# Second attention of a two-layer transformer kernel: order of sums, shift and normalisation, maxima in PSUM, variances over eight batches

## Chip, cores and metric

One core of one Trainium2 chip. The metric is the device time of one execution in microseconds (us), the median of the runs. The engines are TensorE (PE, with its weight loads as PEld), VectorE (DVE), ScalarE (ACT), GpSimd (POOL) and SyncE (SP, which only starts DMAs here).

## What is computed

The input x has 32 batches of 128 tokens with 128 features in fp32. Four blocks follow each other, each added to x: an attention over a context, a mixture of 8 experts (top 2) with a shared expert, a second attention over the same context, and a feed-forward block with 4-bit quantised operands. The change touches the second attention alone:

```python
q = (layernorm(x) @ Wq.T)   -> 16 heads of 8
k, v = ctx @ Wk.T, ctx @ Wv.T
scores = q k / sqrt(8)
attn = softmax(scores, axis=1)      # over the heads, not over the keys
x = x + (attn v) @ Wo.T
```

The softmax runs over the 16 heads: for each pair of query and key the kernel needs the maximum over the heads, the exponentials, their sum over the heads and its reciprocal.

## The kernel before

The second attention is a pipeline over batches, written out by hand: each engine runs a function `step_c(i, u)` for i = 0, 1, 2, ..., in which each call works on an earlier batch i-1 to i-6 (u is the slot in rings of four, `RING`). Engines meet by semaphores only; within an engine the order is that of the calls.

For batch b, the work goes round as follows.

- POOL gathers the two expert outputs of each token from DRAM (`gather`, two indirect DMAs, L457), ACT weighs them (`weigh_experts`, L655), and POOL adds them to x (`add_experts`, two adds, L465). For the first five batches VectorE does the last two (`first_residual`).
- VectorE takes the statistics (`residual_stats`, L1353). After every fourth batch, `rstd_steps` turns four batches' statistics into 1/std with three Newton iterations, 16 dependent instructions on 4 columns (L1366 to L1384). `normalise1` writes xn (L1394). TensorE transposes xn (L946), ACT copies it out, TensorE projects q, k and v (`project1`, L967 to L969), and ACT copies the three out of PSUM (L664, L665, L667). TensorE may transpose the next xn only when V is copied (`s1_v`), as all of them share the bank `ps_in`.
- POOL spreads q over four slots with a mask (`spread1`, L475); TensorE makes the scores in two halves of the queries (`scores1`, L959) into the four banks of `ps_tr`. They stand as key x (head, query).
- VectorE takes the negated maximum over the heads of each half (`max_heads`, L1408) into `head_max`, and `split_max` splits it into a bf16 part shift_hi (L1416) and the rest shift_lo (L1418). TensorE adds both to the scores in PSUM by matmuls with an identity (`shift1`, L975); ACT takes the exponentials of each half into `weights1` (`exponent1`, L674).
- VectorE adds heads 0 to 7 and 8 to 15 (`half_sums`, L1399, 128x1024) into `pair_sum`; TensorE sums the eight that are left with an identity (`sums1`, L1000); VectorE inverts (`invert_sums`, L1404) into `head_sum`.
- Both VectorE (48 of 128 queries, `BY_VECTOR`, L1423) and POOL (80 of 128, L482) multiply `weights1` by it (`normalise_heads`), both waiting for the reciprocals.
- TensorE multiplies by v (`values1`, L991), ACT copies the result (`copy_oT`, L681), TensorE multiplies by Wo (`output1`, L1007), and VectorE adds to x and takes statistics (`add_output1`, L1429, L1431).

In step i the calls stand in this order. TensorE: first quarter of the scores of i-2, transposition of xn i-1, the rest of the scores, projections i-1, values i-5, shift i-2, sums i-3, output i-5. VectorE: maxima and split i-2, half_sums i-3, its normalisation i-4, xn i, add_output1 i-6, statistics i+4, Newton block if i is 3 modulo 4, reciprocals i-3. ACT: copies of xnT, q, k, V of i-1, copy of the attention output i-5, weighing i+5, exponentials i-2. POOL: its normalisation i-4, spread i-1, adds i+5, gather i+9 (two batches a step for i under 4).

## Times and profile before

| | us |
|---|---|
| median of 3 runs | 1069.96 |
| the runs | 1069.96, 1066.52, 1069.99 |
| profiled execution, whole | 1066.73 |
| its span in the profile | 1064.9 |

| engine | busy us | share of the span |
|---|---|---|
| TensorE matmul | 890.0 | 84% |
| VectorE | 798.6 | 75% |
| ScalarE | 504.1 | 47% |
| GpSimd | 451.1 | 42% |

The second attention takes the stretch from about 599 to 938 us of the span. The page gives shares over four stages with different limits, so it is read only to find the stage; the rest is read from the stage's own timeline. In a row of the timeline, the first number is the start, the second the duration, and what stands in brackets is how long the engine had sat idle and for whom. Several like instructions in a row are merged (x8).

### The profile page before, as it was taken

What the parts mean: (1) busy time and instruction counts of PE and PEld (TensorE: products, weight loads), DVE (VectorE), ACT (ScalarE), POOL (GpSimd) and SP (SyncE); (2) the same over time, 40 slices, a digit from 0 to 9 for tenths busy, and PEclk for the clock granted to TensorE, in tenths of its full rate; (3) what the DMA queues carried; (4) which work ended last, traced back from release to release, by engine and by line L of the source; (5) the groups of instructions that cost most, each with busy time, mean ns of one, the idle gap of its engine ahead of it and who ended that gap; (6) DMA issues with size and microseconds to landing.
All of it is one profiled execution on the core that took longest, in us unless ns stands there. A gap on an engine that the chain in (4) does not pass through costs nothing.

```text
span 1064.9 us, 23340 instructions
## 1 busy us (share of the span) xinstructions
PE 890.0 (84%) x7015; PEld 613.4 (58%) x7016; DVE 798.6 (75%) x1715; ACT 504.1 (47%) x1401; POOL 451.1 (42%) x408
## 2 busy tenths in 40 slices
PE   3999999997866999999997478788788888737776
PEld 2677777775543566666665246556555555525554
DVE  4799999997657475545443578889888887879997
ACT  3677777774326444444444133334334233236553
POOL 2221221220001633232321777878778544456664
PEclk9999999999775899999999589999999999969999
DMA  3000000070200111111111110000000000000000
GB/s 126 11 12 8 10 10 7 10 277 7 79 1 11 33 43 40 44 39 42 42 40 39 47 30 22 18 20 20 20 20 18 5 7 1 1 1 15 20 20 25
DMA packets 36513, 33.03 MB, mean 31 GB/s; under 512 B 6557, under 2 KB 33181, under 8 KB 36213
## 3 DMA queue, kind: packets, MB, share of 16 engines
q1 hardware_dynamic: 32117, 23.57, 6.9%
q0 software_dynamic: 4352, 8.92, 3.0%
q8 instruction: 22, 0.36, 0.1%
q14 instruction: 22, 0.18, 0.1%
HBM read 23.56 MB, written 8.91 MB: 30 GB/s over the span
## 4 chain that ended last, share of the span: by engine, by line
PE 64%; DVE 24%; issue 6%; ACT 3%; POOL 2%; DMA 1%; DVEq 1%; ACTq 0%; POOLq 0%
PE ps_tr L890 12%; DVE head_max L1408 6%; PE ps_out L905 6%; PE ps_tr L765 6%; PE ps_tr L975 5%; PE ps_nat L1000 4%; PE ps_nat L776 4%; PE ps_tr L959 3%; PE ps_tr L1051 3%; PE ps_nat L898 3%; PE ps_out L786 3%; PE ps_tr L769 3%; DVE shift_hi L1416 3%; PE ps_out L1059 1%; PE ps_tr L841 1%
## 5 line engine op out<-in xcount | busy, mean ns | idle before, releaser
L561 ACT ACTIVATE probs<-ps_tr,neg_max 128x128 f32<-128x128 f32 x512 | 139.3, 387 | 58.6 <-DVE neg_max L1143 44.5
L443 POOL DMA_INDIRECT xg<-tok_z,slot_tok x72 | 70.4, 977 | 213.3 <-PE ps_in L881 136.5
L890 PE MATMUL ps_tr<-gate_up,xgT 128*128 x288 | 139.5, 608 | 2.1 <-ACT xgT L613 2.1
L482 POOL TENSOR_TENSOR gate_up<-gate_up,head_sum 128x1280 f32<-128x1280 f32 x32 | 94.2, 2943 | 81.1 <-DVE head_sum L1404 81.1
L415 POOL TENSOR_TENSOR slotted<-kT,slot_mask 128x512 f32<-128x512 f32 x32 | 33.3, 1042 | 195.3 <-ACT kT L548 195.3
L1319 DVE COPY y_tile<-ps_out 128x128 f32<-128x128 f32 x72 | 21.0, 292 | 102.1 <-PE ps_out L905 102.1
L1143 DVE TENSOR_REDUCE neg_max<-ps_tr 128x4 f32<-128x512 f32 x128 | 82.1, 682 | 19.2 <-PE ps_tr L769 19.0
L1408 DVE TENSOR_REDUCE head_max<-ps_tr 128x64 f32<-128x1024 f32 x64 | 75.0, 1212 | 26.4 <-PE ps_tr L959 26.3
L613 ACT ACTIVATE xgT<-ps_in,beta,gamma 128x128 f32<-128x128 f32 x72 | 32.9, 457 | 128.9 <-PE ps_in L881 128.9
L674 ACT ACTIVATE gate_up<-ps_tr 128x1024 f32<-128x1024 f32 x64 | 62.9, 1022 | 64.4 <-PE ps_tr L975 64.4
L975 PE MATMUL ps_tr<-shift_hi,identb 128*128 128x512 bf16 x128 | 42.7, 419 | 51.7 <-DVE shift_lo L1418 51.7
L1149 DVE COPY probs<-ps_nat 128x512 f32<-128x512 f32 x128 | 82.2, 683 | 4.7 <-PE ps_out L786 3.4
L765 PE MATMUL ps_tr<-slotted,qT 32*128 32x256 f32 x512 | 75.8, 415 | 2.5 <-POOL slotted L415 2.0
L905 PE MATMUL ps_out<-down,k_space 128*128 x576 | 76.4, 276 | 0.7 <-DVE y_tile L1319 0.6
L959 PE MATMUL ps_tr<-slotted,kT 32*128 32x256 f32 x512 | 69.6, 436 | 5.1 <-POOL slotted L475 1.5
L776 PE MATMUL ps_nat<-ident,probs 128*128 128x128 f32 x512 | 72.4, 275 | 1.5 <-DVE probs L1149 1.5
L890 PEld LDWEIGHTS ps_tr<-gate_up,xgT 128*128 128x128 f32 x288 | 50.2, 195 | 40.2 <-issue 40.2
L1000 PEld LDWEIGHTS ps_nat<-down,ident 128*128 128x128 f32 x512 | 67.2, 204 | 7.2 <-issue 1.9
L905 PEld LDWEIGHTS ps_out<-down,k_space 128*128 128x128 f32 x576 | 70.0, 192 | 1.1 <-issue 1.1
L1051 PE MATMUL ps_tr<-w_guT,probs 128*128 128x352 f32 x128 | 47.7, 496 | 23.5 <-ACT probs L717 20.8
L1000 PE MATMUL ps_nat<-down,ident 128*128 128x128 f32 x512 | 66.5, 286 | 0.9 <-DVE down L1399 0.9
L776 PEld LDWEIGHTS ps_nat<-ident,probs 128*128 128x128 f32 x512 | 60.6, 143 | 10.7 <-ACT probs L561 1.2
(219 smaller groups left out, 2019.2 us busy)
## 6 DMA issues: line engine op xcount, KB each, us to landing
sorted_y<-y_tile SPq DMA_DIRECT2D x72, 64.0 KB, 1.5
ctxT<-ctxT_dram SPq DMA_DIRECT2D x64, 64.0 KB, 1.8
gate_up<-gate_up_dram SPq DMA_DIRECT2D x1, 4096.0 KB
x_res<-x_dram SPq DMA_DIRECT2D x4, 512.0 KB, 5.8
down<-down_dram SPq DMA_DIRECT2D x1, 2048.0 KB
tok_z<-zn SPq DMA_DIRECT2D x8, 256.0 KB, 2.6
out_dram<-down SPq DMA_DIRECT2D x32, 64.0 KB, 1.6
xg<-tok_z,slot_tok POOLq DMA_INDIRECT x72, 2.5
```

The lines of the kernel that those rows point to most:

```text
L482: pool.tensor_tensor(part, part, head_sum[:, u % 2:u % 2 + 1, BY_VECTOR:].broadcast_to([P, H, P - BY_VECTOR]), ALU.mult).then_inc(s1_norm_ ...
L561: ins = act.activation(probs_nat[:, s, j, :], ps_tr[:, s, j * P:(j + 1) * P], ACT.Exp, bias=neg_max[:, u % 2, 4 * s + j:4 * s + j + 1])
L765: pe.matmul(ps_tr[:, j, n * 256:(n + 1) * 256], qT[32 * j:32 * j + 32, u, :], slotted[32 * j:32 * j + 32, u, 2 * n:2 * n + 2, :], start=(n ...
L776: mm = pe.transpose(ps_nat[:, s % 2, j * P:(j + 1) * P], probs_nat[:, s, j, :], ident[:])
L890: pe.matmul(ps_tr[:, 2 * (u % 2) + half, :], xgT[:, u, :], gate_up[:, bass.ds(e, 1), half * F:(half + 1) * F].rearrange("p a f -> p (a f)" ...
L905: mm = pe.matmul(ps_out[:, 0, 0:128], hidT[:, u % 2, c, :], down[:, bass.ds(e, 1), c, :].rearrange("p a d -> p (a d)"), start=(c == 0), st ...
L959: mm = pe.matmul(ps_tr[:, 2 * half + n, pair * 256:pair * 256 + 256], kT[32 * j:32 * j + 32, u, :], slotted[32 * j:32 * j + 32, u, :, half ...
L975: mm = pe.matmul(ps_tr[:, n, :], identb[:], part[:, u % 2:u % 2 + 1, half * HALF:(half + 1) * HALF].broadcast_to([P, 8, HALF]), start=Fals ...
L1000: mm = pe.matmul(ps_nat[:, 0, 0:P], ident[:], pair_sum[:, n, :], start=(n == 0), stop=(n == 7), skip_group_check=True)
L1143: dve.tensor_reduce(neg_max[:, u % 2, 4 * s:4 * s + 4], ps_tr[:, s, :].rearrange("p (j k) -> p j k", j=4), AX.X, ALU.max, negate=True).the ...
L1149: dve.tensor_copy(probsT[:, s, :, :], ps_nat[:, s % 2, :].rearrange("p (j q) -> p j q", j=4)).then_inc(s_pT, 1)
L1408: dve.tensor_reduce(head_max[:, half, :], ps_tr[:, 2 * half:2 * half + 2, :].rearrange("p n (g q) -> p q (n g)", q=HALF), AX.X, ALU.max, n ...
```

## The change

The order of the calls changes on all engines, and with it some buffers.

- TensorE: `sums1` works on batch i-4 in place of i-3 and stands between the projections and the shift; behind the shift come `output1` of i-6 (was i-5) and, last, the values of i-5.
- VectorE: after maxima, split and half_sums come xn i, the statistics, the Newton block if due, the reciprocals of i-4, its share of the normalisation of i-4, and add_output1. `step_c` is fully unrolled on VectorE.
- POOL: its share of the normalisation works on i-5 (was i-4) and waits for VectorE's share of the same batch (`s1_norm_v`), no longer for the reciprocals. Gathers run 12 batches ahead and stand ahead of the adds, which run 9 batches ahead (two batches a step in steps 1 to 4).
- ACT: the copy of the attention output (i-6) comes first in a step, and the copy of V (`copy_v1`) last, behind the exponentials.
- `head_max` lies in PSUM, in the second bank of `ps_nat`, beside the output's columns; the SBUF tile goes away. `pair_sum` has two buffers.
- Statistics are kept for eight batches (`NEWTON_ROWS`), and a Newton block works on eight columns: for batches 4 to 7, 8 to 15, 16 to 23 and 24 to 31.

```diff
+NEWTON_ROWS = 2 * RING
+STATS_AHEAD = 2 * RING
...
+def residual_batches(i):
+    if i == 0:
+        return [LEAD]
+    return [b for b in ([2 * i + 4, 2 * i + 5] if i < 5 else [i + STATS_AHEAD + 1]) if b < B]
+def gather_batches(i):
+    first = {0: [5, 6, 7], 1: [8, 9], 2: [10, 11], 3: [12, 13], 4: [14, 15], 5: [16, 17]}
+    return first[i] if i in first else [b for b in [i + 12] if b < B]
...
-        stats_ring = sb("stats_ring", [P, RING, 6])
+        stats_ring = sb("stats_ring", [P, NEWTON_ROWS, 6])
...
-        pair_sum = down[:, :, :, :].rearrange("p e c d -> p (e c d)")[:, 2048:3072].rearrange("p (h q) -> p h q", q=P)
+        pair_sum = down[:, :, :, :].rearrange("p e c d -> p (e c d)")[:, 2048:4096].rearrange("p (r h q) -> p r h q", r=2, q=P)
...
-        head_max = sb("head_max", [P, 2, HALF])
...
             def normalise_heads(b, u):
-                pool.wait_ge(s1_recip, b + 1)
+                pool.wait_ge(s1_norm_v, b + 1)
...
             def step_c(i, u):
-                if 4 <= i <= B + 3:
-                    normalise_heads(i - 4, u)
+                if 5 <= i <= B + 4:
+                    normalise_heads(i - 5, (u - 5) % RING)
                 if 1 <= i <= B:
                     spread1(i - 1, (u - 1) % RING)
...
-                if i < RING:
-                    gather(LEAD + 2 * i)
-                    gather(LEAD + 2 * i + 1)
-                if i + LEAD < B:
-                    add_experts(i + LEAD)
-                if RING <= i and i + LEAD + RING < B:
-                    gather(LEAD + RING + i)
...
-            for i in range(B + 4):
+                for b in gather_batches(i):
+                    gather(b)
+                for b in residual_batches(i):
+                    add_experts(b)
...
+            for i in range(B + 5):
...
+            def copy_v1(b, u):
                 wait_past(act, s1_pv, b - RING + 1)
                 act.copy(v1[:, u, :, V_AT:V_AT + DH],
                          ps_in[:, 0, 384:512].rearrange("p (h d) -> p h d", h=H)).then_inc(s1_v, 1)
...
             def step_c(i, u):
+                if not known(i) or 6 <= i <= B + 5:
+                    copy_oT(i - 6, (u - 6) % RING)
+                if not known(i):
+                    weigh_experts(i + STATS_AHEAD + 1, (u + STATS_AHEAD + 1) % RING)
                 if not known(i) or 1 <= i <= B:
                     copy_xnT1(i - 1, (u - 1) % RING)
                     project1(i - 1, (u - 1) % RING)
-                if not known(i) or 5 <= i <= B + 4:
-                    copy_oT(i - 5, (u - 5) % RING)
-                if not known(i) or i + LEAD < B:
-                    weigh_experts(i + LEAD, (u + LEAD) % RING)
+                if known(i):
+                    for b in residual_batches(i):
+                        weigh_experts(b, b % RING)
                 for half in range(2):
                     if not known(i) or 2 <= i <= B + 1:
                         exponent1(i - 2, (u - 2) % RING, half)
-            pipelined(act, step_c, B, 7, LEAD)
+                if not known(i) or 1 <= i <= B:
+                    copy_v1(i - 1, (u - 1) % RING)
+            pipelined(act, step_c, B, 7, STATS_AHEAD + 1)
...
-                    mm = pe.matmul(ps_nat[:, 0, 0:P], ident[:], pair_sum[:, n, :],
+                    mm = pe.matmul(ps_nat[:, 0, 0:P], ident[:], pair_sum[:, u % 2, n, :],
...
-                scores_now, sums_now = not known(i) or 2 <= i <= B + 1, not known(i) or 3 <= i <= B + 2
+                scores_now, sums_now = not known(i) or 2 <= i <= B + 1, not known(i) or 4 <= i <= B + 3
                 values_now = not known(i) or 5 <= i <= B + 4
...
                 if not known(i) or 1 <= i <= B:
                     project1(i - 1, (u - 1) % RING)
+                if sums_now:
+                    sums1(i - 4, u)
+                if scores_now:
+                    shift1(i - 2, (u - 2) % RING, 0)
+                    shift1(i - 2, (u - 2) % RING, 1)
+                if not known(i) or 6 <= i <= B + 5:
+                    output1(i - 6, (u - 6) % RING)
                 if values_now:
                     values1_ready(i - 5)
                     values1(i - 5, (u - 5) % RING, range(H))
-                if scores_now:
-                    shift1(i - 2, (u - 2) % RING, 0)
-                    shift1(i - 2, (u - 2) % RING, 1)
-                if sums_now:
-                    sums1(i - 3, (u - 3) % RING)
-                if values_now:
-                    output1(i - 5, (u - 5) % RING)
...
-                wait_past(dve, s1_xn, b - RING + 1)
-                dve.bn_stats(stats_ring[:, u, :],
+                wait_past(dve, s1_xn, b - NEWTON_ROWS + 1)
+                dve.bn_stats(stats_ring[:, b % NEWTON_ROWS, :],
...
+            group_end = {FIRST - 1: (0, FIRST), RING - 1: (FIRST, RING), 2 * RING - 1: (RING, 2 * RING)}
+            for first in range(NEWTON_ROWS, B, NEWTON_ROWS):
+                group_end[first + NEWTON_ROWS - 1] = (first, first + NEWTON_ROWS)
...
-                wait_past(dve, s1_sum, b)
-                dve.tensor_tensor(pair_sum, weights1[:, u, 0:8, :], weights1[:, u, 8:16, :], ALU.add).then_inc(s1_half, 1)
+                wait_past(dve, s1_sum, b - 1)
+                dve.tensor_tensor(pair_sum[:, u % 2, :, :], weights1[:, u, 0:8, :], weights1[:, u, 8:16, :], ALU.add).then_inc(s1_half, 1)
...
+            head_max = ps_nat[:, 1, P:2 * P].rearrange("p (a q) -> p a q", a=2)
...
-                both = head_max[:].rearrange("p a q -> p (a q)")
+                both = ps_nat[:, 1, P:2 * P]
...
             def step_c(i, u):
-                sums_now = not known(i) or 3 <= i <= B + 2
                 if not known(i) or 2 <= i <= B + 1:
                     max_heads(i - 2, 0)
                     max_heads(i - 2, 1)
                     split_max(i - 2, (u - 2) % RING)
-                if sums_now:
+                if 3 <= i <= B + 2:
                     half_sums(i - 3, (u - 3) % RING)
-                if not known(i) or 4 <= i <= B + 3:
+                if FIRST <= i < B:
+                    normalise1(i, u)
+                for b in residual_batches(i - 1) if i >= 1 else ():
+                    residual_stats(b)
+                for b in residual_batches(i - 1) if i >= 1 else ():
+                    if b in group_end:
+                        rstd_steps(b)
+                if 4 <= i <= B + 3:
+                    invert_sums(i - 4, u)
                     normalise_heads(i - 4, u)
-                if not known(i) or FIRST <= i < B:
-                    normalise1(i, u)
-                if not known(i) or 6 <= i <= B + 5:
+                if 6 <= i <= B + 5:
                     add_output1(i - 6, (u - 6) % RING)
-                if not known(i) or i + RING < B:
-                    residual_stats(i + RING, u)
-                    if u == RING - 1:
-                        rstd_steps(NEWTON_SEM // RING * (i + 1) + NEWTON_SEM, slice(0, RING), i + 1 + RING)
-                if sums_now:
...
+            for b in range(LEAD):
+                first_residual(b)
+                residual_stats(b)
+                if b in group_end:
...
+            for i in range(B + 7):
```

## Rows read from the trace of the kernel before

**Rows 1.** Chain of work that ended last, 665 to 905 us, shares by engine and line.
```profile
by line: DVE head_max L1408 21.6%; PE ps_tr L975 17.9%; PE ps_nat L1000 14.8%; PE ps_tr L959 9.6%; DVE shift_hi L1416 8.6%; issue 7.7%; DVE shift_lo L1418 4.3%; DVE gate_up L1423 2.4%; PE ps_in L946 1.9%; PE ps_nat L1007 1.7%; DVE nt L1382 
```

**Rows 2.** Timeline, casts to shift_hi: start us, us, engine, line, operation [idle before].
```profile
656.75 1.04 DVE L1416 CAST shift_hi<-head_max 128x128 bf16<-128x128 f32 x1
...
750.06 0.69 DVE L1416 CAST shift_hi<-head_max 128x128 bf16<-128x128 f32 x1
...
761.41 0.92 DVE L1416 CAST shift_hi<-head_max 128x128 bf16<-128x128 f32 x1
...
770.58 0.92 DVE L1416 CAST shift_hi<-head_max 128x128 bf16<-128x128 f32 x1
...
791.09 0.69 DVE L1416 CAST shift_hi<-head_max 128x128 bf16<-128x128 f32 x1
...
919.90 0.23 DVE L1416 CAST shift_hi<-head_max 128x128 bf16<-128x128 f32 x1
```

**Rows 3.** Timeline of one plain step, weight loads and matmuls of TensorE.
```profile
801.63 1.08 PE L991 MATMUL ps_out<-gate_up,v 128*32 128x128 f32 x32
...
803.75 0.12 PEld L975 LDWEIGHTS ps_tr<-shift_hi,identb 128*128 128x128 bf16 x2 [1.30 <-DVE shift_lo L1418]
...
805.49 1.95 PE L1000 MATMUL ps_nat<-down,ident 128*128 128x128 f32 x16
...
807.59 0.70 PE L959 MATMUL ps_tr<-slotted,kT 32*128 32x256 f32 x4
```

**Rows 4.** Timeline of the same step, VectorE.
```profile
800.05 2.36 DVE L1408 TENSOR_REDUCE head_max<-ps_tr 128x64 f32<-128x1024 f32 x2 [0.80 <-PE ps_tr L959]
...
802.45 0.92 DVE L1416 CAST shift_hi<-head_max 128x128 bf16<-128x128 f32 x1
...
803.61 1.51 DVE L1399 TENSOR_TENSOR down<-gate_up 128x1024 f32<-128x1024 f32 x1
...
805.04 1.21 DVE L1423 TENSOR_TENSOR gate_up<-gate_up,head_sum 128x768 f32<-128x768 f32 x1
...
807.47 0.96 DVE L1404 RECIPROCAL head_sum<-ps_nat 128x128 f32<-128x128 f32 x1
...
809.23 2.36 DVE L1408 TENSOR_REDUCE head_max<-ps_tr 128x64 f32<-128x1024 f32 x2 [0.80 <-PE ps_tr L959]
```

**Rows 5.** Timeline, VectorE: first of 16 Newton instructions, and what follows the last.
```profile
743.55 0.17 DVE L1366 TENSOR_TENSOR nt<-stats_ring 128x4 f32<-128x4 f32 x1
...
746.75 0.96 DVE L1404 RECIPROCAL head_sum<-ps_nat 128x128 f32<-128x128 f32 x1
```

**Rows 6.** Timeline, TensorE: the shift behind a Newton block.
```profile
751.87 0.61 PE L975 MATMUL ps_tr<-shift_hi,identb 128*128 128x512 bf16 x2 [3.77 <-DVE shift_lo L1418]
```

**Rows 7.** Two windows: stretch, us, five engines' busy us (xcount), PEclk, DMA share, GB/s.
```profile
751.80:757.00 5.20, 5.13 (x24) 3.44 (x25) 3.58 (x7) 2.05 (x2) 4.04 (x4) 0.67 0.04 13
...
803.70:808.20 4.50, 4.45 (x30) 3.17 (x30) 4.32 (x7) 2.04 (x3) 3.90 (x4) 1.00 0.06 15
```

**Rows 8.** Lines of VectorE, whole stage: count, duration in ns min/median/max, starts, forms.
```profile
L1399 DVE TENSOR_TENSOR down<-gate_up x32: 1162/1346/1518, 617.4 to 925.1; 128x1024 f32<-128x1024 f32 x32
L1423 DVE TENSOR_TENSOR gate_up<-gate_up,head_sum x32: 945/1205/3647, 629.7 to 931.2; 128x768 f32<-128x768 f32 x32
L1429 DVE TENSOR_TENSOR x_res<-x_res,ps_nat x32: 273/276/289, 651.4 to 937.2; 128x128 f32<-128x128 f32 x16, 128x128 f32 x16
```

**Rows 9.** Timeline of the plain step of rows 4, POOL.
```profile
803.59 0.45 POOL L465 TENSOR_TENSOR x_res<-x_res,zn 128x128 f32<-128x128 f32 x1 [0.30 <-ACT zn L655]
...
804.18 1.25 POOL L465 TENSOR_TENSOR x_res<-x_res,y 128x128 f32<-128x128 f32 x1
...
805.59 1.52 POOL L457 DMA_INDIRECT zn<-sorted_y,rows_i  x1
...
808.51 2.89 POOL L482 TENSOR_TENSOR gate_up<-gate_up,head_sum 128x1280 f32<-128x1280 f32 x1 [0.16 <-DVE head_sum L1404]
```

**Rows 10.** Timeline, POOL: the first spread of the stage.
```profile
601.30 1.04 POOL L475 TENSOR_TENSOR slotted<-qT,slot_mask 128x512 f32<-128x512 f32 x1 [0.87 <-ACT qT L664]
```

32 lines of the change are left out of this document (14 added, 18 removed).

## The prediction

> **What bounds the kernel now.** I read the chain of work that ended last first, over the second attention alone. It alternates between VectorE (the two maxima, the cast to shift_hi, shift_lo) and TensorE (shifts L975, sums L1000, scores L959) [rows 1]. So in each step TensorE waits for VectorE and VectorE then waits for TensorE. Next I took the start of the cast to shift_hi as the clock of a step; in step i it belongs to batch i-2. Of 32 casts six stand in [rows 2]. A plain step lasts 770.58 - 761.41 = 9.17 us. Two steps in every four last 11.35 us (761.41 - 750.06), so four steps take 791.09 - 750.06 = 41.03 us, or 10.26 each. The last cast (step 33) starts at 919.90.
>
> Within a plain step, TensorE waits 1.30 us for shift_lo and is otherwise at work [rows 3]. Its own work is therefore 9.17 - 1.30 = **7.9 us**. VectorE [rows 4] takes 2.40 from the first maximum (800.05) to the cast; half_sums (803.61), its share of the normalisation (805.04), xn, the add and two statistics fill 3.86 up to the reciprocals (807.47), which take 0.96. With 0.5 for cast and shift_lo on their own that is 7.7 us, waits for POOL included.
>
> The long steps come from the Newton steps for the variances. They run from 743.55 to 746.75, 3.2 us for 16 tiny instructions [rows 5]. VectorE is then late, TensorE waits 3.77 us for shift_lo [rows 6], and the stretch behind has a granted clock of 0.67, part of it at the lower level of 1.2 GHz, against 1.00 behind a wait of 1.3 us [rows 7]. One Newton block thus costs 41.03 - 4 x 9.17 = 4.35 us.
>
> VectorE and POOL also hold each other up. The cast takes 0.23 us in the last step and 0.69 to 1.04 elsewhere [rows 2], while a VectorE operation of the same size with one input in PSUM (L1429) is never over 0.29; half_sums (L1399) goes from 1.16 to 1.52, and VectorE's share of the normalisation (L1423) from 0.95 to 3.65, almost the length of POOL's share (2.89) on top [rows 8, 9]. POOL's adds last 0.45 and 1.25 us, the longer one beside half_sums, and its first gather 1.52, beside L1423 [rows 4, 9]. Operations of VectorE with both inputs in SBUF, and POOL's, run one after the other.
>
> **The change, part by part.** The sum is made on the profiled execution: 1066.73 us, of which 1064.9 is the span.
>
> 1. Sums (L1000) before the shift. The sums now belong to batch i-4, whose half sums VectorE made a step earlier (hence two pair_sum buffers). Their 1.78 us fill the time in which TensorE waited 1.30 us. The loop max -> split -> shift -> scores -> max, 9.17 now (809.23 - 800.05), loses the sums (805.49 to 807.59, less some 0.3 for the output: 1.8) and 0.6 of the cast (point 2), and takes in the values, at most 1.08 [rows 3]: 7.9 at most. TensorE's own 7.9 is thus the floor of a plain step; I take 7.95. VectorE's sequence of 7.7 fits too; with half_sums and L1423 at their shortest (1.16 for 1.43 between starts, 0.95 for 1.21) it is 7.2.
>
> 2. head_max in PSUM, and POOL's share behind VectorE's. The cast and shift_lo read PSUM, and so fall in the class of L1429, 0.23 to 0.29 us, whatever POOL does. From the plain step's 0.92 that takes some 0.6 off the loop. POOL's 2.89 us now start about 1 us later than behind the reciprocals and lie beside the add, the maxima and the split. Writing a maximum to PSUM shows in no row; the nearest are the same reductions from PSUM at 1.2 us and PSUM adds at 0.28. The new wait of POOL is for VectorE's share of the same batch; queued behind it on POOL are the spread (TensorE's next scores wait for it), the gathers and the adds (ACT's weighing and VectorE's statistics wait, a step or more later). I take nothing (bounds -0.1 and +0.3 a step, the latter still inside VectorE's slack of 0.2 to 0.7).
>
> 3. ACT's copy of V behind the exponentials. Moved away is its wait behind the values. It must end before the next transposition of xn. It ends about 3.3 us after the shift starts (two exponentials of 1.0 behind the shift's first half of 0.9, and the copy); shift, output, values and the first quarter of the scores take TensorE to 3.5 (an estimate from [rows 3, 4]). It now also waits for this step's values, which end with the exponentials; behind it on ACT stand the copies of the attention output and of xnT, which TensorE wants 0.5 us later or more. So it costs nothing; without that cover it is at most 0.3 a step.
>
> 4. Variances over eight batches: four Newton blocks in the loop's steps 2, 7, 15, 23 in place of seven. Each is still 3.2 us. VectorE has 0.7 to spare in a step without gathers, so a block costs 2.5 where TensorE bounds, and TensorE then waits about as long. No row shows the clock for such a wait; between 1.3 (no fall) and 3.77 (fall) I take no fall, with up to 2 us more as the other end.
>
> 5. POOL, the term that decides. Its step is 2.89 normalisation, 1.04 spread, two gathers (the second ran, with its gap, from 807.11 to 808.35, so 0.94 + 0.3 each), two adds of 0.45 with gaps of 0.15: about **7.5 us** with nothing in the way. In a plain step now, collisions make it 9.0 of 9.17: the normalisation at 808.51 starts as soon as POOL is free [rows 9]. In the loop after, VectorE's half_sums (1.16), xn (about 0.26) and L1423 (0.95) can each meet POOL, and POOL may begin only after the last. Collisions of 1.4 us, as now (1.25 - 0.45 on the add, 1.52 - 0.94 on the gather), give 8.9; all three in full give 9.8. I take **9.3**, above TensorE's 7.95. So while gathers last (to step 19) the step is POOL's. The second batch of gathers in steps 1 to 5 makes this worse earlier: three batches in step 0 put spread 0 behind 2.5 us more gathers, less POOL's idle 0.87 [rows 10], so it starts at 602.9. Steps 1 to 4 each hold four gathers (5.0), four adds (2.4), the spread 1.04 and a collision of 0.8, 9.2 us, up to 639.7. Step 5 adds 2.9 and 1.0 for normalisation and spread (643.6), then 5.0 + 1.2 + 1.4 (651.2); normalisation and spread of step 6 end at 655.1. Scores and maxima behind them take 1.64 + 2.4, so the cast of step 7 starts at 659.2, now 656.75: **2.4 us lost**.
>
> The Trainium skill (SBUF — State Buffer, Who interferes with whom) says that a VectorE instruction with two SBUF inputs contends only with POOL instructions that read SBUF, and infers that descriptor generation is not held up. The gather of 1.52 us that starts during the 128x768 operation speaks against that inference [rows 4, 9]. By the Trainium skill's rule POOL's step would fall by 0.58 to about 8.7, and the whole by 13 x 0.58 = 7.5 us more.
>
> 6. The sum. Casts of steps 8 to 20: 13 x 9.3 = 120.9, to 780.1. Steps 21 to 33: no gathers, POOL's work is 5.0 plus collisions, so TensorE bounds: 13 x 7.95 = 103.4, and one Newton block 2.5: 886.0, against 919.9. The drain has one more step for values and output, and the last normalisations go one after the other: +1. Net -33.9 + 1 = -32.9: span 1032.0, execution **1033.8**. The profiled execution lies 3.2 us under the median of the three runs, whose lowest is 1066.52; I add half of it, rounded up to 1.7: **1035.5 us**.
>
> **Rivals.**
> A. The forecast: POOL bounds to step 19, TensorE after. POOL's term from 8.9 to 9.8 is -5.2 to +6.5; TensorE's from 7.9 to 8.4 is -0.7 to +5.9; the clock behind a Newton block +2: 1029 to 1050. Chance 0.61.
> B. POOL's lag turns on VectorE. When POOL lags, its 2.89 us meet half_sums; VectorE waits as the 3.65 us of [rows 8] show, and its step becomes 7.1 + 2.9 = 10.0. With this in all 26 steps the last cast comes at 659.2 + 26 x 10.0 + 1 = 920: 1069, no change; in the 13 gather steps alone it is +9, 1045, and within A. Today's 9.17, with POOL as full, speaks against it. Chance 0.07 for the whole, and 0.08 for something between, about 1055.
> C. The gathers hardly collide: TensorE bounds from step 7, 13 x 1.35 = 17.6 less: 1018. Against it stands the 1.52 us gather. The rule of the Trainium skill (SBUF — State Buffer, Who interferes with whom) goes half this way, to 1028. Chance 0.09.
> D. Slower, by the clock. Place: TensorE before the values, which now stand ahead of the next scores and wait for POOL's share. If POOL's lag makes that wait as long as 3.77 us, the clock falls each time, and a step lasts 11.35 as it does now behind Newton. In 26 steps: 659.2 + 26 x 11.35 = 954.3, +34 on now, 1103; in the 13 gather steps alone it still ends 8 us before today's kernel. It turns slower from about 17 such steps. The wait would have to grow from today's 1.3 to 3.8, but POOL's excess over TensorE is only 1.4 a step. Chance 0.07.
> E. The change does not do what it says: the step stays at 9.17, since maxima and shift still alternate through a wait I do not see (the copy of V ahead of the transposition). Then only three Newton blocks go, 13 us, less 3.4 at both ends: 1059. Chance 0.08.
>
> **How the numbers follow.** A is likeliest, hence 1035.5. Left out, all above, are B's whole form and D, 0.14, and A's thin ends. The range therefore reaches from C's 1018 to 1060, just over E; A's own range is 1029 to 1050. A measurement of this kernel can tell about 0.5% (5 us) from no change. Faster: A, C, E and B's middle, 0.86. Same: B's whole form 0.07. Slower: D 0.07.
>
> **What the profile after would show.** Casts 9 to 9.7 us apart up to step 19 and about 8 us after; the cast never over 0.3 us; TensorE's wait before the shift gone in plain steps and a wait before the values or scores in the gather steps; POOL with hardly any idle time to step 19, and waiting for VectorE's share after; the first cast some 2 us later, the last at 880 to 892; a granted clock near 1.00 in plain steps. I am wrong if POOL's step is under 8.5 (C), if half_sums waits for POOL's normalisation throughout (B), if the clock falls in plain steps (D), or if the steps without gathers stay above 8.5.

## The result and the profile after

| | before | after |
|---|---|---|
| median, us | 1068.24 of 4 runs | 1035.57 of 4 runs |
| the runs after | | 1035.07, 1046.07, 1035.47, 1035.66 |
| profiled execution, its span | 1066.73, 1064.9 | 1035.07, 1033.3 |

The ratio is 0.973, 95% interval 0.9697 to 0.9763: about 2.7% faster. The prediction was 1035.5.

The page of the kernel after, busy time of the engines (us, share of the span, instructions):

```profile
PE 885.5 (86%) x7015; PEld 614.4 (59%) x7016; DVE 787.8 (76%) x1667; ACT 503.1 (49%) x1401; POOL 444.1 (43%) x408
```

No engine's busy time fell by more than 11 us, and the span fell by 31.6. What went is mostly waiting (busy time includes what an instruction is held up by another engine). The casts to shift_hi, now L1438, again mark the steps (timeline of after, VectorE; compare [rows 2]):

```profile
606.69 0.29 DVE L1438 CAST shift_hi<-ps_nat 128x128 bf16<-128x128 f32 x1
...
655.39 0.29 DVE L1438 CAST shift_hi<-ps_nat 128x128 bf16<-128x128 f32 x1
...
720.35 0.29 DVE L1438 CAST shift_hi<-ps_nat 128x128 bf16<-128x128 f32 x1
...
729.40 0.29 DVE L1438 CAST shift_hi<-ps_nat 128x128 bf16<-128x128 f32 x1
...
776.68 0.29 DVE L1438 CAST shift_hi<-ps_nat 128x128 bf16<-128x128 f32 x1
...
883.36 0.29 DVE L1438 CAST shift_hi<-ps_nat 128x128 bf16<-128x128 f32 x1
```

The cast of step 7 starts at 655.39, of step 20 at 776.68, of step 33 at 883.36. Of the 13 steps between the first two, six take 9.05 (as 729.40 - 720.35), the two with a Newton block 13.27, and the five others, which stand behind such a block, 7.8 to 8.6: together 121.29 us, 9.33 each. From 20 to 33 it is 106.68: plain steps of 7.96, one of 9.06 behind the last gathers, and one of 10.55 with a block.

**A plain step without gathers** (timeline of after, VectorE, POOL and the shift on TensorE):

```profile
852.17 1.29 DVE L1419 TENSOR_TENSOR down<-gate_up 128x1024 f32<-128x1024 f32 x1
...
852.51 0.59 PE L991 MATMUL ps_tr<-shift_hi,identb 128*128 128x512 bf16 x2
...
855.66 2.88 POOL L494 TENSOR_TENSOR gate_up<-gate_up,head_sum 128x1280 f32<-128x1280 f32 x1 [3.28 <-DVE gate_up L1445]
...
857.20 2.37 DVE L1430 TENSOR_REDUCE ps_nat<-ps_tr 128x64 f32<-128x1024 f32 x2 [1.09 <-PE ps_tr L975]
```

Here POOL idles 3.28 us before its share and VectorE 1.09 before the maxima; before the shift TensorE doesn't wait at all. TensorE bounds, at 7.96.

**A full step with gathers** (timeline of after, VectorE, POOL and one row of TensorE):

```profile
719.38 2.88 POOL L494 TENSOR_TENSOR gate_up<-gate_up,head_sum 128x1280 f32<-128x1280 f32 x1
...
720.88 2.46 DVE L1419 TENSOR_TENSOR down<-gate_up 128x1024 f32<-128x1024 f32 x1
...
721.02 0.60 PE L991 MATMUL ps_tr<-shift_hi,identb 128*128 128x512 bf16 x2 [0.70 <-DVE shift_lo L1440]
...
722.22 2.02 POOL L487 TENSOR_TENSOR slotted<-qT,slot_mask 128x512 f32<-128x512 f32 x1
...
723.27 1.06 DVE L1414 TENSOR_SCALAR xn<-x_res,mean_var,rstd 128x128 f32<-128x128 f32 x1
...
724.40 0.98 POOL L469 DMA_INDIRECT zn<-sorted_y,rows_i  x1 [0.15 <-issue]
...
725.62 0.96 DVE L1445 TENSOR_TENSOR gate_up<-gate_up,head_sum 128x768 f32<-128x768 f32 x1
725.68 1.71 POOL L469 DMA_INDIRECT y<-sorted_y,rows_i  x1 [0.30 <-issue]
...
728.43 2.89 POOL L494 TENSOR_TENSOR gate_up<-gate_up,head_sum 128x1280 f32<-128x1280 f32 x1
```

Read the rows of the two engines side by side. half_sums (L1419) starts 1.38 us before POOL's share ends (722.26) and ends 1.08 behind that end: it waited. The spread starts as the share ends, and takes 2.02 in place of 1.04: it waited for half_sums. xn takes 1.06 where 0.34 is its own time (below), since it waited for the spread. The second gather starts 0.06 us behind L1445 and takes 1.71 in place of 0.98. So POOL is held for 0.98 + 0.75 = 1.7 us and VectorE for about 1.25 + 0.7 = 2.0. Neither waits for anything else, so the 9.05 us of the step are 7.3 of POOL's own work with its gaps and 1.7 of being held, and just as well 7.1 of VectorE's own and 2.0 of being held. TensorE waits 0.70 for shift_lo. The gathers show it by number: of the changed kernel's 48 gathers from 600 us on, 12 start while half_sums or L1445 runs, and they take 1.70 to 1.79; the other 36, six of them already under way when such an operation begins, take 0.94 to 0.98.

**A step with a Newton block, with gathers** (timeline of after):

```profile
733.88 0.17 DVE L1388 TENSOR_TENSOR nt<-stats_ring 128x8 f32<-128x8 f32 x1
...
737.91 0.95 DVE L1424 RECIPROCAL head_sum<-ps_nat 128x128 f32<-128x128 f32 x1
...
739.00 3.46 PE L1016 MATMUL ps_nat<-down,ident 128*128 128x128 f32 x16 [2.28 <-DVE head_sum L1424]
...
739.93 2.88 POOL L494 TENSOR_TENSOR gate_up<-gate_up,head_sum 128x1280 f32<-128x1280 f32 x1 [3.17 <-DVE gate_up L1445]
```

The block takes 4.0 us of VectorE (3.1 in the third block, from 804.12, where POOL has no adds). It stands ahead of the reciprocals and of L1445, for which POOL's share now waits: POOL idles 3.17 us. TensorE idles 2.28 before the sums, and these then last 3.46 for the 1.95 of a plain step; a window over them (columns as in [rows 7]) has a granted clock of 0.55, most of it at the lower level of 1.2 GHz:

```profile
720.40:729.40 9.00, 8.09 (x81) 5.47 (x81) 8.76 (x12) 3.66 (x9) 8.38 (x7) 1.00 0.07 22
739.00:742.50 3.50, 3.46 (x16) 3.17 (x16) 3.46 (x5) 0.00 (x0) 2.57 (x1) 0.55 0.00 0
```

The clock does not fall behind every such wait. Behind the third block, in the steps without gathers, TensorE waits 2.23 us before the shift, and the window behind has a granted clock of 1.00 (timeline, then window, of after):

```profile
812.70 0.61 PE L991 MATMUL ps_tr<-shift_hi,identb 128*128 128x512 bf16 x2 [2.23 <-DVE shift_lo L1440]
...
812.60:816.00 3.40, 3.30 (x44) 2.13 (x46) 3.37 (x5) 2.04 (x3) 0.57 (x1) 1.00 0.01 2
```

**Behind the loop** (timeline of after; the drain):

```profile
887.41 3.60 DVE L1419 TENSOR_TENSOR down<-gate_up 128x1024 f32<-128x1024 f32 x1
...
896.73 2.88 POOL L494 TENSOR_TENSOR gate_up<-gate_up,head_sum 128x1280 f32<-128x1280 f32 x1 [0.89 <-DVE gate_up L1445]
```

The last half_sums waits for POOL's share, and the last values start 0.1 us behind the last share, at 899.71. From the last cast to the first instruction of VectorE in the feed-forward block it is 20.14 us (903.50 - 883.36) against 17.94 before (937.84 - 919.90). The feed-forward block, which the change leaves alone, takes 129.8 us against 127.1. A window of it, kernel before:

```profile
950.00:960.00 10.00, 7.98 (x28) 4.67 (x27) 8.48 (x18) 7.48 (x14) 6.38 (x7) 0.81 0.01 2
```

and the stretch that answers to it, kernel after:

```profile
915.50:925.50 10.00, 8.65 (x24) 5.02 (x24) 7.45 (x16) 6.01 (x12) 5.34 (x6) 0.59 0.01 2
```

Its granted clock is lower (0.59 against 0.81). The difference is no larger than that between single executions: in the profiled executions of the experiments below the same block, with the same code, takes 127.1 to 134.2 us. The stage, too, starts (first transposition of xn) anywhere from 590.3 to 596.2 us in them. So neither can be put down to the change.

### The profile page after: what moved, and what is told of

The parts are those of the page before. It is cut to its first block, busy times and chain, and to the rows that moved or that the text cites. A ratio compares the mean times of both kernels' runs of the same rounds, so it can differ in the third digit from the quotient of the medians.

```text
span 1033.3 us, 23035 instructions
## 1 busy us (share of the span) xinstructions
PE 885.5 (86%) x7015; PEld 614.4 (59%) x7016; DVE 787.8 (76%) x1667; ACT 503.1 (49%) x1401; POOL 444.1 (43%) x408
## 4 chain that ended last, share of the span: by engine, by line
PE 61%; DVE 25%; issue 6%; POOL 4%; ACT 3%; DMA 1%; DVEq 1%; ACTq 0%; POOLq 0%
PE ps_tr L906 12%; PE ps_out L921 6%; PE ps_tr L781 6%; PE ps_nat L792 4%; DVE ps_nat L1430 4%; DVE down L1419 4%; PE ps_tr L1067 3%; PE ps_nat L914 3%; PE ps_out L802 3%; PE ps_tr L785 3%; PE ps_tr L975 3%; PE ps_tr L991 2%; PE ps_nat L1016 2%; PE ps_out L1007 2%; DVE head_sum L1424 2%
## 5 line engine op out<-in xcount | busy, mean ns | idle before, releaser
L622 ACT ACTIVATE xgT<-ps_in,beta,gamma 128x128 f32<-128x128 f32 x72 | 32.9, 457 | 126.8 <-PE ps_in L897 126.8
L1430 DVE TENSOR_REDUCE ps_nat<-ps_tr 128x64 f32<-128x1024 f32 x64 | 75.6, 1225 | 21.5 <-PE ps_tr L975 21.3
L1016 PEld LDWEIGHTS ps_nat<-down,ident 128*128 128x128 f32 x512 | 63.7, 203 | 6.6 <-issue 5.4
L1419 DVE TENSOR_TENSOR down<-gate_up 128x1024 f32<-128x1024 f32 x32 | 59.0, 1843 | 0.0
```

What stands on the lines that cost most here:

```text
L1016: mm = pe.matmul(ps_nat[:, 0, 0:P], ident[:], pair_sum[:, u % 2, n, :], start=(n == 0), stop=(n == 7), skip_group_check=True)
L1419: dve.tensor_tensor(pair_sum[:, u % 2, :, :], weights1[:, u, 0:8, :], weights1[:, u, 8:16, :], ALU.add).then_inc(s1_half, 1)
L1430: dve.tensor_reduce(head_max[:, half, :], ps_tr[:, 2 * half:2 * half + 2, :].rearrange("p n (g q) -> p q (n g)", q=HALF), AX.X, ALU.max, n ...
```

## The experiments

Each ratio is to the kernel before on the same chip; the changed kernel's is 0.973. In the code below, three dots stand for lines left out. "Casts" is the time from the first to the last cast, 276.67 us in the changed kernel.

**1. The maxima back in SBUF.**

```diff
+        head_max = sb("head_max", [P, 2, HALF])
...
-            head_max = ps_nat[:, 1, P:2 * P].rearrange("p (a q) -> p a q", a=2)
...
-                both = ps_nat[:, 1, P:2 * P]
+                both = head_max[:].rearrange("p a q -> p (a q)")
```

> The changed kernel with one part undone: head_max back in SBUF. In the changed kernel the cast to shift_hi is 0.29 us in every step. Theory (VectorE operations whose inputs all lie in SBUF wait for POOL, those with a PSUM input do not): the cast waits again for POOL's share of the normalisation or its spread, 0.6 to 1.9 us a step, which stands ahead of the shift. In gather steps about 1 us of it is covered by the time between VectorE's add and the scores, elsewhere TensorE's 0.3 us wait covers it: +0.3 to +0.6 us a step, 8 to 18 us in all, near 1048 us. Rival (the reordering alone moved POOL away from the split, the tile's place brings nothing): within 2 us of the changed kernel's 1035.6.

Measured: 1043.74 us, ratio 0.9774 (0.9751 to 0.9797): 8 us more than the changed kernel, the low end of what was expected. Plain steps take 8.31, Newton steps are followed by one of 9.9 to 10.1. But the full gather steps are *shorter*, 8.46 for 9.05 (timeline of this kernel):

```profile
709.94 2.89 POOL L495 TENSOR_TENSOR gate_up<-gate_up,head_sum 128x1280 f32<-128x1280 f32 x1 [0.89 <-DVE gate_up L1444]
...
713.15 0.93 DVE L1437 CAST shift_hi<-head_max 128x128 bf16<-128x128 f32 x1
...
714.15 0.98 POOL L470 DMA_INDIRECT zn<-sorted_y,rows_i  x1
...
714.39 1.21 DVE L1420 TENSOR_TENSOR down<-gate_up 128x1024 f32<-128x1024 f32 x1
715.53 0.34 DVE L1415 TENSOR_SCALAR xn<-x_res,mean_var,rstd 128x128 f32<-128x128 f32 x1
...
718.41 2.89 POOL L495 TENSOR_TENSOR gate_up<-gate_up,head_sum 128x1280 f32<-128x1280 f32 x1 [0.89 <-DVE gate_up L1444]
```

The cast is held once, by the spread, and half_sums thereby starts behind both of POOL's long operations. A gather that is under way neither holds half_sums nor is held by it. POOL's work without collisions is 8.47 - 0.89 = 7.6 us, as the prediction had it. In this kernel, then, POOL does not set the step: it has 0.9 to spare. The 1.7 us of holding in the changed kernel's 9.05 come with the tile's place, the only difference between the two. That it brings them on by letting half_sums start earlier, inside POOL's share, is read from the rows (720.88, where the share ends at 722.26; here 714.39, where share and spread ended at 712.83 and 714.00).

**2. The same move alone, in the kernel before** (the diff of 1 the other way round).

> The kernel before with one part of the change alone: head_max in PSUM. Theory (the cast no longer waits for POOL, and stands in the loop): plain steps from 9.17 to 8.6 where no gathers run and to 9.0 where POOL was full, the steps of a Newton block lose about 1 us (cast 0.69 to 0.29, shift_lo 1.03 to 0.29): -10 to -13, near 1057. Rival (the time moves into half_sums, which then waits for POOL, and the loop is no shorter): 0 to -2, near 1067.

Measured: 1050.98 us against 1066.58, ratio 0.9827 (0.978 to 0.9873). Plain steps fall from 9.17 to 8.55, by the 0.6 of the prediction. The whole falls by 15.6, more than the 10 to 13 expected. By themselves these few lines bring about half of the gain of the whole change; with the rest of the change in place they bring a quarter (8 us, experiment 1). The rival holds in part: where POOL is full, half_sums now takes up to 2.75 us (at 713.93), where it never took more than 1.52 in the kernel before [rows 8], and some of these steps take 9.56. The faster cast moves half_sums into POOL's long operations here too.

**3. Newton blocks of four.**

```diff
-            for first in range(NEWTON_ROWS, B, NEWTON_ROWS):
-                group_end[first + NEWTON_ROWS - 1] = (first, first + NEWTON_ROWS)
+            for first in range(NEWTON_ROWS, B, RING):
+                group_end[first + RING - 1] = (first, first + RING)
```

> The changed kernel with Newton blocks over four batches again, the rest as it is: blocks in steps 2, 4, 7, 11, 15, 19, 23, so three more (4, 11, 19), each of 16 instructions, 3.2 us. The changed trace shows the step of a block at 13.27 us against 9.05, of which the next three steps give 2.6 back (8.61, 7.96, 7.95). Theory (POOL's queue bounds the gather steps, so POOL's idle 3.2 us is made good): +1.6 to 2.5 each, +5 to +7, near 1042. Rival (VectorE bounds them, so nothing is given back when blocks come more often): +3.2 to +4.2 each, +10 to +13, near 1047.

Measured: 1043.48 us, ratio 0.9792 (0.975 to 0.9834); casts 282.41, 5.7 more for three more blocks, 1.9 each. The step of the block at 706.70 takes 13.26, and the next three 8.62, 7.95 and 7.96 where full ones take 9.05: more than half of a block is given back. The profiled execution is the shortest of its runs, 1039.25; where the others spent 2 to 10 us more is not known.

**4. Block behind VectorE's share.**

```diff
-                for b in residual_batches(i - 1) if i >= 1 else ():
-                    if b in group_end:
-                        rstd_steps(b)
                 if 4 <= i <= B + 3:
                     invert_sums(i - 4, u)
                     normalise_heads(i - 4, u)
+                for b in residual_batches(i - 1) if i >= 1 else ():
+                    if b in group_end:
+                        rstd_steps(b)
```

> The changed kernel with the Newton block moved behind VectorE's reciprocals and share of the normalisation; same instructions. POOL's share then starts without waiting 3.2 us for the block, and TensorE's sums do not wait 2.3 us for the reciprocals. Theory (POOL's queue bounds the gather steps): the idle 3.2 us of POOL goes in blocks 7 and 15, 1.6 us each net, and 0 to 1 us elsewhere: -3 to -5, near 1032. Rival (VectorE is full in these steps, its work is the same): 0, +-1, near 1035.5.

Measured: 1053.32 us, ratio 0.9859 (0.9803 to 0.9916): the expectation was wrong. Timeline of this kernel:

```profile
746.16 2.88 POOL L494 TENSOR_TENSOR gate_up<-gate_up,head_sum 128x1280 f32<-128x1280 f32 x1
...
746.27 2.80 DVE L1402 TENSOR_TENSOR nt<-rstd 128x8 f32<-128x8 f32 x1
...
751.91 2.35 DVE L1430 TENSOR_REDUCE ps_nat<-ps_tr 128x64 f32<-128x1024 f32 x2
...
754.96 1.03 PE L991 MATMUL ps_tr<-shift_hi,identb 128*128 128x512 bf16 x2 [7.77 <-DVE shift_lo L1440]
```

POOL no longer idles, but its share falls into the block, where an instruction on 8 columns waits 2.80 for it. The maxima come later, TensorE waits 7.77 us, the shift behind runs at 1.03 for 0.60, and the step takes 16.2. Ahead of L1445, where the changed kernel has it, the block keeps POOL's share off and is held little (4.0 us, for 3.1 alone).

**5. POOL waits for the reciprocals again.**

```diff
-                pool.wait_ge(s1_norm_v, b + 1)
+                pool.wait_ge(s1_recip, b + 1)
```

> The changed kernel, but POOL's share of the normalisation waits for the reciprocals of its batch again, not for VectorE's share; still batch i-5. In gather steps POOL is late anyway (share starts 2 us after VectorE's ended), so nothing changes there. In the 13 steps without gathers POOL sits idle for VectorE. Theory (whoever starts first holds the port, and VectorE's share follows its own reciprocals at once, while POOL needs a semaphore): VectorE wins nearly always, 0 to +3 us, near 1036. Rival (POOL wins as in the last steps of the kernel before, where VectorE's share took 3.65 us): VectorE waits 2.9 us in each of 13 steps against a slack of 0.9, +20 to +26 us, near 1058.

Measured: 1036.29 us, ratio 0.9725 (0.9687 to 0.9762), casts 276.26. The wait alone changes nothing, as the theory had it. Where POOL is full its queue sets the start. In the steps without gathers VectorE's share starts first, by 0.04 us (856.89, 0.96 long), and POOL's, at 856.93, takes 3.66 in place of 2.88. The new place of the share (a step later) stays.

**6. The sums behind the shift.**

```diff
-                if sums_now:
-                    sums1(i - 4, u)
                 if scores_now:
                     shift1(i - 2, (u - 2) % RING, 0)
                     shift1(i - 2, (u - 2) % RING, 1)
+                if sums_now:
+                    sums1(i - 4, u)
```

> The changed kernel with the sums back behind the shift (still batch i-4). Theory (the sums filled TensorE's wait for shift_lo and left the loop): the loop is maxima 2.4 + split 0.6 + shift 1.74 + sums 1.8 + output 0.3 + values 0.9 + scores 1.64 = 9.4 us, so the steps without gathers go from 7.96 to 9.4 (13 x 1.4 = 19 us) and the gather steps from 9.05 to about 9.4 (some 3 us): near 1057. Rival (the step is set by VectorE and POOL, TensorE's order is of no account): gather steps stay at 9.05 and plain ones rise by under 0.5: under 1042.

Measured: 1087.59 us, ratio 1.0187 (1.014 to 1.0233), slower than before. Two steps in the timeline of this kernel, TensorE:

```profile
860.69 0.60 PE L991 MATMUL ps_tr<-shift_hi,identb 128*128 128x512 bf16 x2 [1.43 <-DVE shift_lo L1440]
...
870.24 1.03 PE L991 MATMUL ps_tr<-shift_hi,identb 128*128 128x512 bf16 x2 [1.43 <-DVE shift_lo L1440]
```

Windows behind the first and the second of them:

```profile
860.70:863.50 2.80, 2.80 (x18) 1.95 (x19) 1.40 (x2) 1.68 (x2) 0.06 (x1) 1.00 0.02 5
870.20:873.00 2.80, 2.76 (x7) 1.03 (x8) 1.46 (x2) 0.78 (x1) 0.12 (x1) 0.52 0.03 10
```

Both waits are 1.43 us, and a step is 9.56, near the 9.4 expected. But behind the second the granted clock is 0.52, against 1.00 behind the first, and that step takes 11.25; in the stretch without gathers that is about every third step. The expectation, near 1057, was too low by 30 us: it priced the wait and not the clock. The kernel before also waited in its plain steps, but less (1.30 before the weight loads [rows 3], where it is 1.61 here), and kept its clock there (1.00 in [rows 7]). So in the changed order, filling the wait brings 1.6 us a step and keeps the clock as well; against the kernel before, whose plain steps ran at the full clock, only the time of the wait was won.

**7. The copy of V ahead of the exponentials.**

```diff
+                if not known(i) or 1 <= i <= B:
+                    copy_v1(i - 1, (u - 1) % RING)
...
                         exponent1(i - 2, (u - 2) % RING, half)
-                if not known(i) or 1 <= i <= B:
-                    copy_v1(i - 1, (u - 1) % RING)
```

> The changed kernel with ACT's copy of V back ahead of the exponentials. It waits for the values of batch i-5, which TensorE now makes behind the shift. Theory (the copy was moved because the exponentials would wait for the values): the exponentials start some 3.2 + 0.3 us behind the shift's start in place of 1.1, and the next scores need the first of them: 4.5 us in place of 2.9, +1.6 us in each of the 13 plain steps and +0.5 in the gather steps: +27, near 1062. Rival (the exponentials have that much time): within 3 us of the changed kernel's 1035.6.

Measured: 1120.13 us, ratio 1.049 (1.0457 to 1.0523). Timeline of this kernel:

```profile
884.69 0.28 ACT L678 COPY v<-ps_in 128x128 f32<-128x128 f32 x1 [5.86 <-PE ps_out L1007]
...
886.03 0.70 PE L975 MATMUL ps_tr<-slotted,kT 32*128 32x256 f32 x4 [1.40 <-ACT gate_up L685]
...
887.67 1.23 DVE L1430 TENSOR_REDUCE ps_nat<-ps_tr 128x64 f32<-128x1024 f32 x1 [3.40 <-PE ps_tr L975]
```

ACT waits for the values with the exponentials queued behind, and TensorE's next scores wait for these. Steps take 11.0 to 13, with a mean granted clock of 0.81 from 884 to 956. The copy's new place is thus what lets the values stand last on TensorE. The direction was as expected, the size was not: 84.6 us more than the changed kernel, three times the 27 expected. The expectation priced the wait alone; how much of the rest is the clock was not separated.

**8. One gather a batch.** The second expert's rows are not gathered, so this part is missing from the result; the tile's old contents are weighed and added in its place, so only the gather is missing from the work. The counts that wait for the gathers are halved with it (not shown).

```diff
-                for n, y in enumerate((zn, y2)):
+                for n, y in enumerate((zn,)):
```

> The changed kernel with one gather per batch in place of two: the rows of the second expert are not gathered (y2 keeps the shared expert's rows, which are weighed and added as before), so the output is another. POOL's step loses 1.25 us of its 7.5. Theory (POOL's queue is what makes the gather steps 9.05; with it at 6.3 us it keeps up, its share no longer meets half_sums): gather steps at 7.96 as the others, 9 steps x 1.1 and 1 us at each end: -11 to -13, near 1024. Rival (VectorE's and POOL's collisions make the step whatever POOL's load): the collisions on half_sums and the spread, 2 us, stay, and the gather steps stay over 8.6: above 1031.

Measured: 1016.42 us, ratio 0.9516 (0.9471 to 0.9562), 8 us less than expected. From step 9 on, all steps without a block, gathers or not, take 7.8 to 8.0, but for those behind the last two blocks (9.4). The one gather is still held (1.79 us at 704.76), but with 1.3 us less of work POOL's share ends before half_sums starts, which takes 1.38 in place of 2.46. POOL idles 0.90 before its share (timeline of this kernel), and TensorE bounds:

```profile
700.58 2.89 POOL L494 TENSOR_TENSOR gate_up<-gate_up,head_sum 128x1280 f32<-128x1280 f32 x1 [0.90 <-DVE gate_up L1445]
```

**9. The adds ahead of the gathers, from step 6.**

```diff
-                for b in gather_batches(i):
-                    gather(b)
+                if i < 6:
+                    for b in gather_batches(i):
+                        gather(b)
                 for b in residual_batches(i):
                     add_experts(b)
+                if i >= 6:
+                    for b in gather_batches(i):
+                        gather(b)
```

In the first steps the gathers must stay ahead: step 0 adds batch 5, which it gathers itself, so with the adds ahead in every step the kernel waits for itself and never ends.

> The changed kernel, with POOL's two adds ahead of its two gathers from step 6 on. In a full step of the changed kernel (9.05 us) POOL's second gather starts beside VectorE's share of the normalisation and lasts 1.71 us in place of 0.98. Theory (the step is made of POOL's work plus what its operations are held when they start beside a two-input SBUF operation of VectorE): the adds, at 0.46 each, now come where VectorE reads PSUM (the reciprocals), the first gather is under way when VectorE's share starts, and the second starts behind it: up to 0.7 us less in each of some 11 full steps, 8.3 to 8.6 us a step and 1028 to 1033 us in all. Rival (only the amount of POOL's work counts, and where it stands does not, as the next collision takes up what this one gives): steps stay at 9.05 and the time at 1035 to 1037. Second rival: an add now starts beside VectorE's share and is itself held for up to 0.8 us, and VectorE's share with it: 9.1 or more a step, 1037 or more.

Measured: 1035.02 us, ratio 0.9706 (0.9666 to 0.9746), casts 272.00, 4.7 less. Full steps take 8.47 (timeline of this kernel):

```profile
721.63 2.46 DVE L1423 TENSOR_TENSOR down<-gate_up 128x1024 f32<-128x1024 f32 x1
...
721.96 1.04 POOL L487 TENSOR_TENSOR slotted<-qT,slot_mask 128x512 f32<-128x512 f32 x1
...
722.96 1.45 POOL L477 TENSOR_TENSOR x_res<-x_res,zn 128x128 f32<-128x128 f32 x1
...
725.22 0.98 POOL L469 DMA_INDIRECT zn<-sorted_y,rows_i  x1 [0.21 <-issue]
...
725.79 0.96 DVE L1449 TENSOR_TENSOR gate_up<-gate_up,head_sum 128x768 f32<-128x768 f32 x1
726.50 1.06 POOL L469 DMA_INDIRECT y<-sorted_y,rows_i  x1 [0.30 <-issue]
```

The same work in another order: the first gather is under way when L1449, which is L1445 in this kernel, starts; the second starts 0.25 us before its end and is held for only 0.1. One hold of 1.0 is left on POOL, on the add, and 8.47 is 7.4 of POOL's own and 1.1 of being held. The steps and the casts came out as the theory had it. The median did not: it was to be 1028 to 1033, and 1035.02 is within what the rival gave, so in the whole time the gain can't be told from the changed kernel.

**10. The weighing and the adds in VectorE, out of ACT and POOL.** `first_residual` takes every batch, as two multiply-adds.

```diff
-                for b in residual_batches(i):
-                    add_experts(b)
...
                 for b in residual_batches(i - 1) if i >= 1 else ():
+                    first_residual(b)
                     residual_stats(b)
```

> The changed kernel with the two weighings on ACT and the two adds on POOL replaced, for batches from 5 on, by VectorE's two multiply-adds of 0.35 us (as the first five batches have them). POOL loses 1.2 us a step, VectorE gains 0.75 (7.05 to 7.8 against TensorE's 7.96). Theory (POOL's load decides, as one gather less brought every step to 7.96): the gather steps go to 8.0 to 8.3, -6 to -10, near 1028; steps 20 to 22, without gathers but with adds, lose nothing. Rival (VectorE has no room: its two new operations with both inputs in SBUF collide too): the gather steps stay near 9 or rise, 1035 to 1042.

Measured: 1029.62 us, ratio 0.9632 (0.9568 to 0.9695); casts 267.05. It beats the kernel before, and its interval ends just below the changed kernel's, which starts at 0.9697. Full steps take 8.13 (timeline of this kernel):

```profile
710.95 1.70 DVE L1409 TENSOR_TENSOR down<-gate_up 128x1024 f32<-128x1024 f32 x1
711.72 1.79 POOL L469 DMA_INDIRECT zn<-sorted_y,rows_i  x1
...
712.83 0.34 DVE L1353 SCALAR_TENSOR_TENSOR x_res<-zn,weight,x_res 128x128 f32<-128x128 f32 x1
...
715.81 2.90 POOL L494 TENSOR_TENSOR gate_up<-gate_up,head_sum 128x1280 f32<-128x1280 f32 x1 [1.06 <-DVE gate_up L1435]
```

Two such multiply-adds, 0.7 us on VectorE, take 1.2 off POOL (two adds of 0.46 with gaps of 0.15), which then idles 1.06 a step. Of the holds two are left: 0.5 us on half_sums (1.70) and 0.8 on a gather (1.79). VectorE does not idle in these steps, so it bounds them now.

**11. VectorE's share 64 queries in place of 48.**

```diff
-BY_VECTOR = 48
+BY_VECTOR = 64
```

> The changed kernel with VectorE taking 64 of 128 queries of the normalisation in place of 48: POOL's share 2.89 to about 2.3, VectorE's 0.96 to about 1.25. Theory (POOL's load decides in the gather steps): their step falls by 0.3 to 0.6, -3 to -6 us; plain steps stay at 7.96 as VectorE has 0.9 to spare: near 1031. Rival (the two are bound together, what POOL loses VectorE gains): gather steps fall by under 0.2 and plain steps rise: 1034 to 1038.

Measured: 1033.27 us, ratio 0.9678 (0.9642 to 0.9714). Full steps take 8.34, 6.7 of POOL's own and 1.6 of being held (a gather of 1.78 and an add of 1.24, at 707.54 and 710.58); but the step behind a block takes 9.15 to 9.46 (8.61 and 7.8 in the changed kernel), as VectorE has less room. Only partly a gain, and not one that can be told from the changed kernel.

## Why the prediction held, and where it did not

The sum came out at the measured value, and that it came so close is partly luck. The terms differ from the measured ones by more than the total does, and cancel: steps 8 to 20 took 0.4 us more than predicted and steps 21 to 33 0.8 more (106.68 for 105.9), the start lost 1.1 less, the stage began 2.7 earlier, the drain took 1.2 more and the feed-forward block 2.7 more. The span is 1.3 longer than predicted, and the median lies 0.5 above the profiled execution where 1.7 were added. The mechanism held in the main; what failed in it stands below.

- **Sums before the shift: as predicted.** The plain step is 7.96 (7.95 predicted), bound by TensorE, and undoing it costs 1.6 us a step in experiment 6 and the clock on top.
- **head_max in PSUM: as predicted** for the cast (0.29, never more) and for the loop (0.62 in experiment 2); the write of the maximum takes no longer than before. That it moves half_sums into POOL's share, with 1.7 us of holding on POOL a full step, was not seen.
- **Copy of V at no cost: as predicted.** TensorE does not wait in the plain step. Experiment 7 gives what the other place costs.
- **Four Newton blocks: half right.** Where TensorE bounds a block costs 10.55 - 7.96 = 2.6 (2.5 predicted). In the gather steps it was to cost nothing beside POOL's 9.3, and this step of the prediction failed. It costs 4.2 at once and gives 2.2 to 2.6 back in the steps behind, net 1.6 to 2.0: from 13.27 + 8.61 + 7.96 + 7.95 - 4 x 9.05 = 1.6 at step 8, and 13.27 + 7.83 + 8.07 - 3 x 9.05 = 2.0 at step 16. POOL's share waits behind the block through VectorE's share. The block was taken at 3.2 us; it is 3.1 without gathers and 4.0 with them. I took no fall of the clock, and there was none behind the third block's wait of 2.23, but in the gather steps the clock fell to 0.55 behind one of 2.28.
- **"The step is POOL's", at 9.3: the sum held, the picture only in part.** 121.29 us for 13 steps (120.9 predicted) is 13 x 9.05 = 117.7 plus two blocks' 3.6. A full step is POOL's own 7.3 (7.5 predicted) plus 1.7 of being held (1.4 to 2.4 predicted), and the same kind of sum gives experiment 9's 8.47 and experiment 11's 8.34. Of the two engines it is POOL's load that counts: experiments 10 and 11 give part of it to VectorE, and the step gets shorter. What failed is the picture of POOL alone. VectorE does not idle either, and half_sums waits behind POOL's share in every full step, for about 1.25 us, as rival B had it with 2.9. So TensorE's wait stands before the shift (0.70, for shift_lo) and not before values or scores, as forecast. Against B the prediction set that today's POOL is as full; what makes the difference is the moment at which half_sums starts, and the faster cast moves it. Nor are the collisions a fixed toll: they were taken over from the kernel before, and order alone changes them (1.7 here, 1.1 in experiment 9).
- **The start: right in the first half.** The first cast came 1.5 us later relative to the stage's start (1.6 predicted): 606.69 - 590.36 = 16.33 against 607.83 - 593.03 = 14.80. By step 7 it was 1.3 later in place of 2.4. The stage itself started 2.7 us earlier in the profiled execution of after (590.36 against 593.03, the first transposition of xn), which no step of the prediction had; single executions differ by as much (above).
- **The drain: mis-sized.** +2.2 for +1. Its rows show a half_sums of 3.60 and shares one behind the other; which of them makes the 1.2 was not separated.
- **The rest.** +2.7 us in the feed-forward block, at a lower clock and within what single executions differ by. With the last cast at -36.5 (of which -2.7 is the earlier start), +2.2 and +2.7 make the -31.6 of the span; predicted were -33.9 + 1 = -32.9.
- **The rule weighed in the prediction.** The Trainium skill (SBUF — State Buffer, Who interferes with whom) infers that descriptor generation isn't held up by a VectorE operation with two SBUF inputs. The runs decide between it and the row of 1.52 us [rows 9]: the gather is held when it *starts* beside one (1.71 and 1.79 in the fences above), and not when it is under way (0.98 in experiments 1 and 9). So the inference doesn't hold for the start. The Trainium skill's rule in the same section, that such an operation and a GpSimd one that reads SBUF keep each other out, agrees with the trace: 2.02 for 1.04 on the spread, 1.45 for 0.46 on the add.

## What to carry to other kernels

Two engines that hold each other can't be costed by the sums of their own work: what is added by holding depends on when each operation starts. Draw both sequences on one time line after the change and look at what starts while the other's operation runs. A faster operation can move the next one into a collision (8.46 became 9.05 here), and reordering, at no work, takes part of it back (8.47). In this kernel the block of small dependent instructions did best where the other engine is kept waiting anyway (experiment 4 is 18 us slower). And a wait of TensorE can cost more than its length: experiment 6 lost its clock in about every third step behind a wait of 1.43 us.

## What the runs showed of the hardware that was not expected

- A VectorE instruction on 8 columns took 2.80 us beside POOL's 2.88: the hold is the other's remaining time, whatever the size of what is held.
- An indirect gather is held at its start only: 0.98 when under way, 1.06 when it starts 0.25 us before the end of VectorE's operation, 1.71 when it starts 0.06 behind its start.
- The clock fell behind waits of 1.43 us in some steps and not in others (0.52 and 1.00 behind equal waits in experiment 6). The wait alone does not tell it: behind 2.28 us it was 0.55 and behind 2.23 us 1.00 in the changed kernel.
